# A mixture-of-experts stage done in pairs of image halves, with its output product turned and turned back

## The edit

One unit is now a pair: the same tiles and expert for both halves of the image. The input product fills both pH banks, each over the whole array, and signals once; the next pair waits for both gelus. The weights are still spread and multiplied in for one half at a time. The output product is turned: `wout` (64 columns) is stationary and `hid` moves, all tiles at once, one half of the image into partitions 0 to 63 of pY, the other into 64 to 127. The bias products are turned in the same way, on rows padded with zeros to 128. After the last expert of a group ScalarE copies pY to the new buffer `ychan`, TensorE transposes its 3 or 4 tiles into a bank that it shares with other work, and VectorE adds that to the image, both halves at once.

```diff
-WINDOWS = [(32, "b", 8), (40, "f", 10), (48, "f", 8), (56, "f", 10), (64, "f", 8), (72, "f", 10), (80, "f", 9),
-           (88, "f", 9), (96, "b", 8), (104, "b", 8), (112, "b", 8)]
+WINDOWS = [(32, "b", 4), (40, "f", 5), (48, "f", 4), (56, "f", 5), (64, "f", 4), (72, "f", 5), (80, "f", 4),
+           (88, "f", 5), (96, "b", 4), (104, "b", 4), (112, "b", 4)]
...
-    units = {"b": [("B", "b", k, e) for k in range(NCH) for e in range(E // 2)],
-             "f": [("F", "f", k, e) for k in range(NCH) for e in range(E)]}
+    last = {"f": E - 1, "b": E // 2 - 1}
+    pairs = {"b": [("B", "b", j, e) for j in range(NG) for e in range(E // 2)],
+             "f": [("F", "f", j, e) for j in range(NG) for e in range(E)]}
     for tick, tag, n in WINDOWS:
-        todo, units[tag] = units[tag][:n], units[tag][n:]
+        todo, pairs[tag] = pairs[tag][:n], pairs[tag][n:]
         span = 2 * (3 if tick % S == 0 else 5)
-        for u, (st, *unit) in enumerate(todo):
-            put_half(2 * tick + span * u // n, st, "expert_in", *unit)
-        for u, (st, *unit) in enumerate(todo):
-            half = 2 * tick + 3 + S * u // n
-            put_half(half, st, "expert_mask", *unit)
-            put_half(half + 1, st, "expert_weigh", *unit)
-            put_half(half + 2, st, "expert_out", *unit)
-            if unit[-1] == (E if tag == "f" else E // 2) - 1:
-                put_half(half + 3, st, "expert_add", *unit)
-    assert not units["b"] and not units["f"]
+        for u, (st, *pair) in enumerate(todo):
+            put_half(2 * tick + span * u // n, st, "expert_in", *pair)
+        for u, (st, *pair) in enumerate(todo):
+            for wh in range(WH):
+                half = 2 * tick + 3 + S * (WH * u + wh) // (WH * n)
+                put_half(half, st, "expert_mask", *pair, wh)
+                put_half(half + 1, st, "expert_weigh", *pair, wh)
+            put_half(half + 2, st, "expert_out", *pair)
+            if pair[-1] == last[tag]:
+                put_half(half + 3, st, "y_copy", *pair[:2])
+                tick_ = half // 2 + 2
+                put(S * (tick_ // S) + 9 if 3 <= tick_ % S <= 8 else tick_, st, "y_t", *pair[:2])
+    assert not pairs["b"] and not pairs["f"]
 
...
-        obias = {t: sb(f"obias_{t}", [PROWS, WH, PARTS, C], BF16) for t in "fb"}
+        obias = {t: sb(f"obias_{t}", [128, PARTS, WH, C], BF16) for t in "fb"}
...
+        ychan = sb("ychan", [128, WIDE])
...
# ScalarE
-            def expert_in(body, a, t, k, e):
+            def expert_in(body, a, t, j, e):
 
                 use(GELU)
-                n, u = cols(k)[-1], body.nth("unit", t, k, e)
-                slot = body.use[("unit", t, k, e)][1] % HSLOTS
+                n, u = GROUPS[j][1] * TILE, body.nth("unit", t, j, e)
+                slot = body.use[("unit", t, j, e)][1] % (HSLOTS // WH)
                 act.wait_ge(*upto("h_ready", u + 1))
-                act.wait_ge(*upto("expert_done", u - (HSLOTS - 1)))
-                go(hid[:, slot, :n], pH[slot % HBANKS][:, :n], ACT.Gelu, bias=hbias[t][:, e:e + 1]).then_inc(sems["gelu_done"], 1)
+                act.wait_ge(*upto("expert_done", u - (HSLOTS // WH - 1)))
+                for wh in range(WH):
+                    go(hid[:, WH * slot + wh, :n], pH[wh][:, :n], ACT.Gelu,
+                       bias=hbias[t][:, e:e + 1]).then_inc(sems["gelu_done"], 1)
+            def y_copy(body, a, t, j):
+                n = GROUPS[j][1] * TILE
+                act.wait_ge(*upto("expert_done", body.nth("unit", t, j, E - 1 if t == "f" else E // 2 - 1) + 1))
+                if body.before[("ychan", t, j)]:
+                    (stage, _, side, i), ago = body.before[("ychan", t, j)]
+                    image = {"F": body.it + 1, "M": body.it, "B": body.it - 1}[stage] - ago
+                    act.wait_ge(*nth(f"y_added_{side}", image, i + 1))
+                go(ychan[:, :n], pY[:, :n], ACT.Copy).then_inc(sems[f"y_copied_{t}"], 1)
 
...
# VectorE
-            def expert_weigh(body, a, t, k, e):
-                n, u = cols(k)[-1], body.nth("unit", t, k, e)
-                slot = body.use[("unit", t, k, e)][1] % HSLOTS
-                dve.wait_ge(*upto("gelu_done", u + 1))
-                dve.wait_ge(*upto("w_ready", u + 1))
+            def expert_weigh(body, a, t, j, e, wh):
+                n, u = GROUPS[j][1] * TILE, body.nth("unit", t, j, e)
+                slot = WH * (body.use[("unit", t, j, e)][1] % (HSLOTS // WH)) + wh
+                dve.wait_ge(*upto("gelu_done", WH * u + wh + 1))
+                dve.wait_ge(*upto("w_ready", WH * u + wh + 1))
                 dve.tensor_tensor(hid[:, slot, :n], hid[:, slot, :n], pW[:, :n], ALU.mult).then_inc(sems["weighed"], 1)
 
-            def expert_add(body, a, t, k, e):
-                wh, j0, n, _ = cols(k)
-                dst = (x12 if t == "f" else x3)[:, j0:j0 + n, wh, :]
-                dve.wait_ge(*upto("expert_done", body.nth("unit", t, k, e) + 1))
+            def y_t(body, a, t, j):
+                j0, n = GROUPS[j]
+                dst = (x12 if t == "f" else x3)[:, j0:j0 + n, :, :].rearrange("p j a c -> p (j a c)")
+                bank = shared(body, "y_t", t, j)
                 if t == "b":
                     dve.wait_ge(*nth("xh_added", a))
-                dve.tensor_tensor(dst, pY[0:TILE, :n * C].rearrange("p (j c) -> p j c", c=C), dst,
-                                  ALU.add).then_inc(sems[f"y_added_{t}"], 1)
+                dve.tensor_tensor(dst, bank[0:TILE, :n * WH * C], dst, ALU.add).then_inc(sems[f"y_added_{t}"], 1)
 
...
# TensorE
-            def expert_in(body, a, t, k, e):
-                wh, j0, n, m = cols(k)
-                u = body.nth("unit", t, k, e)
-                local = body.use[("unit", t, k, e)][1]
-                if (k, e) == (0, 0):
+            def expert_in(body, a, t, j, e):
+                j0, n = GROUPS[j]
+                c0, m = j0 * TILE, n * TILE
+                u = body.nth("unit", t, j, e)
+                if (j, e) == (0, 0):
                     pe.wait_ge(*nth(f"dual_done_{t}", a, NG))
-                pe.wait_ge(*upto("gelu_done", u - (HBANKS - 1)))
-                mm(pH[local % HBANKS][:, :m], win[t][:, wh, e * 128:(e + 1) * 128],
-                   dual[t][:, j0 * TILE:j0 * TILE + m], start=True, stop=True).then_inc(sems["h_ready"], 1)
-            def expert_mask(body, a, t, k, e):
-                wh, j0, n, m = cols(k)
-                if (k, e) == (0, 0):
+                pe.wait_ge(*upto("gelu_done", WH * u))
+                for wh in range(WH):
+                    i = mm(pH[wh][:, :m], win[t][:, wh, e * 128:(e + 1) * 128], dual[t][:, c0:c0 + m],
+                           start=True, stop=True)
+                i.then_inc(sems["h_ready"], 1)
+            def expert_mask(body, a, t, j, e, wh):
+                j0, n = GROUPS[j]
+                c0, m = j0 * TILE, n * TILE
+                if (j, e, wh) == (0, 0, 0):
                     pe.wait_ge(*nth(f"wT_done_{t}", a, len(WT_TILES)))
-                pe.wait_ge(*upto("weighed", body.nth("unit", t, k, e)))
-                rhs = wT[t][:, j0 * TILE:j0 * TILE + m]
+                pe.wait_ge(*upto("weighed", WH * body.nth("unit", t, j, e) + wh))
+                rhs = wT[t][:, c0:c0 + m]
                 if t == "f":
                     mm(pW[:, :m], pick[:, wh * E + e, 0:1].broadcast_to([128, 128]), rhs, start=True,
                        stop=True).then_inc(sems["w_ready"], 1)
@@ -1210,21 +1235,31 @@
                     mm(pW[:, :m], pick[:, wh * E + 2 * e:wh * E + 2 * e + 2, :].rearrange("p a c -> p (a c)"), rhs,
                        start=True, stop=True).then_inc(sems["w_ready"], 1)
 
-            def expert_out(body, a, t, k, e):
-                wh, j0, n, m = cols(k)
-                local = body.use[("unit", t, k, e)][1]
+            def expert_out(body, a, t, j, e):
+                j0, n = GROUPS[j]
+                c0, m = j0 * TILE, n * TILE
+                slot = WH * (body.use[("unit", t, j, e)][1] % (HSLOTS // WH))
                 if e == 0:
-                    free(body, "y", t, k)
-                    for q in range(n):
-                        for p in range(PARTS):
-                            mm(pY[0:TILE, q * C:(q + 1) * C], wT[t][0:PROWS, (j0 + q) * TILE:(j0 + q + 1) * TILE],
-                               obias[t][:, wh, p, :], start=(q == 0 and p == 0), stop=False, skip_group_check=True)
-                pe.wait_ge(*upto("weighed", body.nth("unit", t, k, e) + 1))
+                    free(body, "y", t, j)
+                    for p in range(PARTS):
+                        mm(pY[:, :m], obias[t][:, p, :, :].rearrange("p a c -> p (a c)"), wT[t][:, c0:c0 + m],
+                           start=(p == 0), stop=False, skip_group_check=True)
+                pe.wait_ge(*upto("weighed", WH * body.nth("unit", t, j, e) + WH))
+                for wh in range(WH):
+                    i = mm(pY[wh * C:wh * C + C, :m], wout[t][:, e, :], hid[:, slot + wh, :m],
```

(56 more changed lines are left out.)

## The program it belongs to

```python
x = x + conv3x3(ln(x)) + conv_bias                      # 32 images, 56 x 56 tokens, 64 channels
# mixture "f": 8 experts, 64 -> 128 -> 64, top 2 of a softmax over 8
y = sum(we[e] * (gelu(xf @ W1[e] + b1[e], approximate=False) @ W2[e] + b2[e]) for e in range(8))
t = t + y
x = mamba(ln(x)) + x                                    # 16 states, scan along the rows
# mixture "b": 8 experts, 64 -> 64 -> 64, top 2, renormalised
t = t_n + sum(combine[:, e] * (gelu(t_n @ w1[e] + b1[e]) @ w2[e] + b2[e]) for e in range(8)) + t
```

## Baseline

| | before |
|---|---|
| time, median of 3 runs | 15955.85 us (15952.06 to 15957.45) |
| span of the profiled execution | 15928.8 us |
| VectorE busy | 13091.2 us, 82% |
| TensorE busy, matmul records | 11140.8 us, 70% |
| TensorE busy, weight loads | 6852.7 us, 43% |
| GpSimd busy | 8863.7 us, 56% |
| ScalarE busy | 8220.0 us, 52% |
| chain that ended last, by engine | PE 44%, DVE 31%, issue 16%, POOL 5%, ACT 3% |

### Profiler output for the unedited kernel

The page is one execution under the profiler, slowest core; times in us unless marked ns, Lnnn a source line. Parts: engine busy times, 40 slices in busy tenths (PEclk is TensorE's granted clock), DMA queues, the critical chain, the costliest instruction groups (busy, mean ns, idle before and its releaser), DMA issues.

```text
span 15928.8 us, 214099 instructions
## 1 busy us (share of the span) xinstructions
PE 11140.8 (70%) x56647; PEld 6852.7 (43%) x56647; DVE 13091.2 (82%) x20540; ACT 8220.0 (52%) x14900; POOL 8863.7 (56%) x5792
## 2 busy tenths in 40 slices
PE   5676667766677766677666777666776667766676
PEld 3344444444444444444443444444444444444443
DVE  3888888888888888888888888888888888888886
ACT  2555555555555555555455555545554555545453
POOL 2655555555565555655555555556555555555564
PEclk7787778877788877788777888778887778877776
DMA  0000000000000000000000000000000000000000
GB/s 9 3 1 5 5 5 5 5 1 5 5 5 5 1 5 5 5 5 1 5 5 5 5 5 1 5 5 5 5 1 5 5 5 5 2 4 5 5 3 5
DMA packets 216755, 68.76 MB, mean 4 GB/s; under 512 B 214161, under 2 KB 215361, under 8 KB 215361
## 3 DMA queue, kind: packets, MB, share of 16 engines
q1 hardware_dynamic: 215360, 52.98, 1.8%
HBM read 27.27 MB, written 25.69 MB: 3 GB/s over the span
## 4 chain that ended last, share of the span: by engine, by line
PE 44%; DVE 31%; issue 16%; POOL 5%; ACT 3%; DVEq 1%; ACTq 0%; POOLq 0%; SPq 0%; DMA 0%
PE pY L1225 11%; PE pH L1195 10%; DVE state L1060 7%; DVE state L1055 5%; DVE hid L997 4%; PE pB L1259 3%; PE pC L1259 3%; PE pY L1151 3%; PE pM L1250 3%; PE pW L1207 2%; PE pY L1221 2%; POOL ysum L591 2%; DVE state L1040 1%; PE pM L1241 1%; PE pM L1237 1%
## 5 line engine op out<-in xcount | busy, mean ns | idle before, releaser
L591 POOL TENSOR_TENSOR ysum<-ysum,state 128x448 f32<-128x448 f32 (+1 forms) x3584 | 5378.3, 1501 | 4918.9 <-DVE state L1040 4893.1
L1060 DVE TENSOR_TENSOR_SCAN state<-dA,state 128x448 f32<-128x448 f32 (+1 forms) x4096 | 4752.2, 1160 | 3.3
L1055 DVE TENSOR_TENSOR state<-dtx,pB 128x448 f32<-128x448 f32 (+1 forms) x4096 | 2271.1, 554 | 854.2 <-PE pB L1259 830.1
L997 DVE TENSOR_TENSOR hid<-hid,pW 128x336 f32<-128x336 f32 (+1 forms) x3072 | 1699.1, 553 | 1498.9 <-PE pW L1207 841.4
L776 ACT ACTIVATE dA<-dt,A 128x440 f32<-128x440 f32 (+1 forms) x4096 | 2155.1, 604 | 982.9 <-POOL dt L572 980.7
L1259 PE MATMUL pB<-bc,pickm 128*128 128x448 bf16 (+1 forms) x4096 | 1593.4, 389 | 1483.5 <-DVE state L1055 1376.3
L1225 PEld LDWEIGHTS pY<-wout_f,hid 128*112 128x112 f32 x14336 | 1877.8, 199 | 1029.2 <-DVE hid L997 728.5
L1040 DVE TENSOR_TENSOR state<-state,pC 128x448 f32<-128x448 f32 (+1 forms) x4096 | 2273.2, 555 | 1.1
L1225 PE MATMUL pY<-wout_f,hid 128*112 128x64 f32 x14336 | 1950.9, 283 | 414.1 <-DVE hid L997 411.2
L715 ACT ACTIVATE hid<-pH,hbias_f 128x448 f32<-128x448 f32 (+1 forms) x2048 | 1177.9, 583 | 1402.0 <-PE pH L1195 1380.2
L1195 PE MATMUL pH<-dual_f,win_f 128*128 128x448 f32 (+1 forms) x4096 | 1794.7, 534 | 3.0
(11 more groups left out here) (198 smaller groups left out, 16836.7 us busy)
## 6 DMA issues: line engine op xcount, KB each, us to landing
xin<-in_x_dram SPq DMA_DIRECT2D x128, 196.0 KB
out_dram<-x SPq DMA_DIRECT2D x128, 196.0 KB
win_f<-in_L_ffn_W_dram SPq DMA_DIRECT2D x2, 256.0 KB
win_b<-in_L_ffn_w_dram SPq DMA_DIRECT2D x2, 128.0 KB
wout_f<-in_L_ffn_W_dram SPq DMA_DIRECT2D x1, 256.0 KB
cw<-in_L_conv_kernel_dram SPq DMA_DIRECT2D x3, 48.0 KB
wout_b<-in_L_ffn_w_dram SPq DMA_DIRECT2D x2, 64.0 KB
ex<-in_L_ffn_b_dram SPq DMA_DIRECT2D x6, 2.0 KB
```

Of the source, the lines that this page charges most:

```text
L591: TT(ysum[:, k % 2, :n], before, state[:, t % NST, :n], ALU.add).then_inc(sems["acc_done"], 1)
L997: dve.tensor_tensor(hid[:, slot, :n], hid[:, slot, :n], pW[:, :n], ALU.mult).then_inc(sems["weighed"], 1)
L1055: dve.tensor_tensor(st, dtx[:, k % 2, :n], pB[:, :n], ALU.mult).then_inc(sems["dBu_done"], 1)
L1060: dve.tensor_tensor_scan(out=st, data0=dA[:, s, :n], data1=st, initial=0.0, op0=ALU.mult, op1=ALU.add).then_inc(sems["scan_done"], 1)
```

## Timing with the edit

New time over old: 1.0223, so slower.

The change makes the kernel slower: 16305.85 us, median of 4 runs (16296.73 to 16309.97), against 15953.95 us for the kernel before, a ratio of 1.0223 (95% interval 1.0208 to 1.0237). 15,550 us was forecast.

A forecast was written before the change was run, and what follows sets the result against it. The prediction took TensorE's in-order queue to set the pace where experts run: 15,956 us less 1,100 for the turned output and bias products, plus 700 given back, about 15,550 us, range 15,050 to 16,020.

The forecast's parts named there:

- What bounds the kernel: Stretches with experts: TensorE's in-order queue sets the pace; VectorE's multiplications into hid idle 1498.9 us, mostly waiting for pW.
- The gain of the turned output product: Output product: a pair falls from 1.6 or 2.1 us to 0.65 or 0.87, 1,650 us of TensorE time over 1,536 pairs.
- The span term: Output and bias products, lines 1225 and 1221: about 2,050 us of chain; at 45% of that, some 1,100 us go.
- The input pairs: Input product: a pair must wait for both gelus of the pair before; priced only within the joint 700 us.
- VectorE's limit: Stretches with experts: VectorE soon ends the tick instead, with only 7.6 us of 30 to give; within the joint 700 us.
- 700 us of give-back: Whole kernel: VectorE's limit, the wait for both gelus, copy, transposes, shared bank and falling clock together return 700 us.
- strongest way to a slower kernel: Expert stretches: clock falls from 0.89 to about 0.65, 1 us stall per pair, about 16,150 us; chance of slower 0.18.
- The clock: TensorE: granted clock falls with its work, 0.64 where busy 17.25 us of 30, 0.89 where 27.43; within the 700 us.
- The fall to 0.65: Expert stretches: in the strongest slower case the clock drops from 0.89, and every remaining product takes a third longer.
- The copy, the transposes and the shared bank: After a group's last expert: new work on ScalarE and TensorE, with no price of its own, within the joint 700 us.

## Afterwards

### Why the prediction was wrong

**The outcome and its cause.** The change made the kernel 2.2% slower (16,306 for 15,954 us) because it hands TensorE's two input banks to ScalarE as one: the gelus start only when both products are done, and the next pair's products only when both gelus are. The engines then take turns, TensorE's in-order queue stands still, and pB, which VectorE needs for every tick of the recurrence, and pW, which it needs for every multiplication into `hid`, stand behind. With the banks handed over one by one and nothing else altered the kernel took 15,753 us, 1.0% less than before the change. VectorE's waits for pW and pB follow: 2749 us in all with the change, 2253 us with the banks handed over one by one, 2347 us with a signal for each product alone (15,879 us), 2518 us with a wait for each bank alone (16,088 us). Before the change they were 2257 us, with another 164 us of waiting for pY and for gelus, of which 22 us are left with the banks handed over one by one.

**What bounds the kernel: right.** The prediction said that TensorE's in-order queue sets the pace where the experts run. VectorE's work barely changed (13,063 for 13,091 us busy), yet its idle time ahead of the multiplications into `hid` followed TensorE's queue: 1498.9 us before, 1737.1 with the change, 1363.3 with the banks handed over one by one.

**The gain of the turned output product: right in sign, its queue time 1.6 to 2.3 times too large.** The prediction took 0.80 us for a unit of three tiles, the length of six merged records, hence 1.6 us for a pair, and put the turned pair at 0.65 us. But the end of a matmul record is not when the queue moves on. In the kernel before (start, length) the weight load of the next job begins 0.54 us after the six, its matmul 0.64 us after:

```profile
8372.58 0.67 PEld L1225 LDWEIGHTS pY<-wout_f,hid 128*112 128x112 f32 x6 [1.30 <-DVE hid L997]
8372.58 0.80 PE L1225 MATMUL pY<-wout_f,hid 128*112 128x64 f32 x6 [1.03 <-DVE hid L997]
...
8373.12 0.14 PEld L1207 LDWEIGHTS pW<-wT_f,pick 128*128 128x128 bf16 x1
8373.22 0.35 PE L1207 MATMUL pW<-wT_f,pick 128*128 128x448 bf16 x1
```

and in the kernel after both begin 0.71 to 0.72 us after the start of a whole pair:

```profile
8131.22 0.20 PEld L1250 LDWEIGHTS pY<-hid,wout_f 128*64 128x64 f32 x4 [1.69 <-DVE hid L1019]
...
8131.93 0.10 PEld L1232 LDWEIGHTS pW<-wT_f,pick 128*128 128x128 bf16 x1 [0.52 <-issue]
8131.94 0.32 PE L1232 MATMUL pW<-wT_f,pick 128*128 128x336 bf16 x1
```

A pair of three tiles thus fell from 1.08 to 0.71 us by the weight loads, and from 1.28 to 0.72 us by the matmuls, the next job's weight load counted in: by 0.37 to 0.56 us. For four tiles it fell by 0.58 to 0.78 us: from 1.48 or 1.68 us (twice 0.74 and 0.84 us, from 8401.85 to 8402.59 and 8402.69 in the trace of the kernel before) to 0.90 (8011.79 to 8012.69 in that of the kernel after). Over 768 pairs of each that is an estimated 730 to 1,030 us of queue at the full clock, not 1,650. The span term has the same fault: the prediction let 45% of the 2,050 us of chain in the output and bias products remain and 1,100 us go, where the starts leave 56 to 66% and take 700 to 900 us. The runs agree in sign: with output and bias products put back to the form before while the input stays paired, the kernel was 840 us slower, at a lower clock. Against the kernel before, little of it is left: with the banks handed over one by one, all the rest of the change gained 1.0%, and 1.2% with the halves of the input product also in slots of their own. No run has the turned product alone.

The Trainium skill, TensorEngine Tiling (Array Packing), section When to Use Tiling, advises this very move: where the moving operand has 64 columns, swap stationary and moving and use two column tiles. The trace agrees that it pays, by the 0.37 to 0.56 us of queue above.

**The input pairs: the step that failed.** The prediction named the wait of a pair's input product for both gelus of the pair before, but lumped it with VectorE's limit, the copy, the transposes, the shared bank and the clock into 700 us of give-back, without working out its loop. Two input products of 448 columns (1.77 us) and two gelus (1.16 us) make a loop of 3.0 us where the engines take turns; in a burst it comes out in the trace of the kernel after (products at 8153.46, 8156.48, 8159.50 us). A tick of the recurrence took 2.46 us in the kernel before, between two scans of VectorE:

```profile
8368.59 1.08 DVE L1060 TENSOR_TENSOR_SCAN state<-dA,state 128x448 f32<-128x448 f32 x1
...
8371.05 1.08 DVE L1060 TENSOR_TENSOR_SCAN state<-dA,state 128x448 f32<-128x448 f32 x1
```

Handed over one by one, the bank mostly came back in time: mixture f's input products waited 9.9 us for a gelu in place of 229.6, though TensorE's weight loads for both mixtures still waited 279.8 us, of 730.2. The prediction priced such a stall, 1 us at each of 1,536 pairs, only as part of its strongest way to a slower kernel, and did not add it up: 1,536 us of stall against 1,100 us gained give about 16,390 us without any loss of clock, and not the 16,150 us that it named. The measured worth of the whole handover was 553 us, or 0.36 us a pair. It is set by the single signal (alone worth 427 us) more than by the double wait (alone worth 218 us), and the prediction had named the wait only. So of the 756 us between the 15,550 us that were forecast and the 16,306 us measured, 553 us are the handover; the other 203 us are net gain that was counted and did not come. The span term above, 200 to 400 us too large, can hold them; no run parts them further.

**The clock: it fell, but it is not what decided.** The mean granted clock went from 0.792 to 0.767 of 2.4 GHz, with matmul records 66% of the span instead of 70%. But the kernel with the banks handed over one by one ran at 0.781 and that with the halves in slots of their own at 0.784, both below the kernel before, and both faster than it. Nor did the clock simply fall with TensorE's work, as the prediction had it: in the stretches with experts TensorE was busy 75% of the time both with the change and with the banks handed over one by one, at 0.82 and 0.85, and 81% before, at 0.85 (the windows below). The fall to 0.65 that it feared there did not come. Part of the 553 us can have come by way of the clock, which rose from 0.767 to 0.781. That the clock costs some of what the turned product brings is likely; no run isolates it. Over the ticks with experts (33rd to 127th) of one image the windows show (length; busy and count of TensorE, its weight loads, VectorE, ScalarE, GpSimd; clock) for the kernel before

```profile
7739.06:8075.65 336.59, 271.66 (x1494) 183.13 (x1491) 279.92 (x476) 196.66 (x354) 177.12 (x126) 0.85 0.03 6
```

for the kernel after

```profile
7906.13:8252.21 346.07, 258.35 (x894) 107.84 (x893) 280.21 (x468) 196.27 (x362) 176.54 (x126) 0.82 0.02 5
```

and with the banks handed over one by one

```profile
7653.54:7982.59 329.05, 246.63 (x894) 104.19 (x893) 280.07 (x468) 199.52 (x362) 176.52 (x126) 0.85 0.02 5
```

In all three VectorE has 280 us of work; the time follows its idle time, 57, 66 and 49 us. The 17.0 us between the second and the third, times 32 images, are 545 of the 553 us.

**The copy, the transposes and the shared bank: small as far as the rows show.** VectorE waited 52.2 us in all for the transposed tiles, TensorE 64.4 us for the copy, and the transposes hold 142.6 us of matmul records, the copy 125.5 us of ScalarE. They are part of the kernel that is 1.0% faster than before, in which a cost that the prediction did not name is gone as well, TensorE's 318.8 us of waiting for pY to be added before the next bias products (none listed in any kernel with pairs, the one without copy and transposes included); what they cost by themselves was not tried.

### What to carry to other kernels

When jobs are merged, look first at what one signal and one wait now cover. Two banks filled together and read together are one bank: give each its own signal at its own product and its own wait, even where the jobs stand together in the schedule. Price what an in-order queue gains by the distance between the starts of neighbouring jobs, not by the length of the records, and follow a handover round its whole loop, against the period of the engine that waits behind it.

### What the hardware showed that was not expected

On column halves, two f32 products of 448 columns take a 0.97 us burst, but over the whole array, two take 1.77 us, both at the full clock (timeline of the changed kernel):

```profile
8009.09 1.77 PE L1218 MATMUL pH<-dual_f,win_f 128*128 128x448 f32 x4 [1.24 <-ACT hid L726]
...
8011.79 0.97 PE L1250 MATMUL pY<-hid,wout_f 128*64 128x448 f32 x4
```

So halves overlap nearly in full. But the old form was less dear than its records look: six records (three f32 products of 64 columns), each with a weight load of 112 columns, passed in 0.54 us up to the next weight load, 0.09 us a record, though a record's mean length is 283 ns.

A signal saved is not always time saved. The Trainium skill, TensorE: Matmul & The Clock Gate, section The cost: per-tile semaphore tail, gives about 26 ns for each increment that is left out where tiles run concurrently. Here the two input products run one after the other, and the added signals, one more for each of 1,536 pairs, made the kernel 427 us faster, 0.28 us a pair: a consumer that starts one product earlier is worth far more than the increment.
